# One transformer layer on one core: normalises, up products, a weight load and the tail reordered, idle products added

## The diff under test

- Step 3: the first four up products go ahead of the contexts instead of one, the next three ahead of the output product; ScalarE's GELUs, values and keys of that step are put in the matching order.
- Even steps from 4 on: VectorE's `normalise2(s - 1)` and `normalise1(s + 3)` move from ahead of the turning of the probabilities to behind `low_context`, and `low_part2` and ScalarE's `high_part2` go later too.
- Steps 0 to 2: PE runs 4, 4 and 9 products of ones with ones, whose result nobody reads, ahead of the contexts.
- The load of w2 is issued only when the values of chunk 1 have landed in `v_x`, and behind `prefill(6)`.
- Tail: the normalised chunk 15 is turned by PE and split from PSUM, not by a DMA; in step 15 the eighth up product goes ahead of the output product and `parts(m, 3)` ahead of the residual; the last slice `f` of the last block is taken for all four tiles in a pass of its own.

```diff
@@ -204,6 +204,14 @@
 
             return BANK_FF + 1 if c == 1 else BANK_FF
 
+        def turn2(c):
+
+            return 2 if c == NC - 1 else c
+
+        def bank_turned2(c):
+
+            return BANK_K if c == NC - 1 else BANK_FF
+
         def bank_k(c, g):
 
             return 1 if c == 0 and g == 1 else BANK_K
@@ -295,15 +303,15 @@
                 if live(s + 1):
                     values_placed(s + 1)
                 if s == 0:
+                    prefill(6)
+                    sp.wait_ge(vx_landed[1], 64)
                     sp.dma_start(w12[:, 1, :], w2).then_inc(wff_landed[1], 16)
-                    prefill(6)
                 if live(s + 7):
                     prefill(s + 7)
                 if s >= 3:
                     n2_turned(s - 1)
                 if BY_PE <= s + 3 < NC:
                     n1_turned(s + 3)
-            n2_turned(NC - 1)
             for p in range(2):
                 store(LAST - 1, p)
             for t in range(BT):
@@ -491,9 +499,9 @@
 
             def low_turned2(c):
 
-                dve.wait_ge(n2t_hi, c + 1)
+                dve.wait_ge(n2t_hi, turn2(c) + 1)
                 nc.vector.tensor_tensor(n2_t[:, KT:2 * KT, ring(c):ring(c) + CT],
-                                        ps[:, BANK_FF, :].rearrange("p (k n) -> p k n", k=KT),
+                                        ps[:, bank_turned2(c), :].rearrange("p (k n) -> p k n", k=KT),
                                         n2_t[:, 0:KT, ring(c):ring(c) + CT], ALU.subtract).then_inc(n2t_lo, 1)
 
             def softmax_top(c):
@@ -723,9 +731,6 @@
                     ternary(4)
                 elif n is not None:
                     parts(n, 3)
-                    normalise2(s - 1)
-                    if live(s + 3):
-                        normalise1(s + 3)
                 else:
                     normalise2(s - 1)
                 turn_probs(s)
@@ -757,10 +762,13 @@
                     low_part2(s - 1)
                     statistics1(s + 4)
                 elif n is not None:
+                    normalise2(s - 1)
                     parts(n, 7)
-                    low_part2(s - 1)
+                    if live(s + 3):
+                        normalise1(s + 3)
                     if live(s + 4):
                         statistics1(s + 4)
+                    low_part2(s - 1)
                 else:
                     if live(s + 4):
                         aggregate1(s + 4)
@@ -769,6 +777,7 @@
                     parts(m, 1)
                     if s == NC - 1:
                         parts(m, 2)
+                        parts(m, 3)
                 residual(s)
                 statistics2(s)
                 aggregate2(s)
@@ -778,12 +787,11 @@
                     parts(m, 2)
                 if live(s + 4) and (s == 3 or n is not None):
                     aggregate1(s + 4)
-            parts(LAST - 1, 3)
             parts(LAST - 1, 4)
             normalise2(NC - 1)
             parts(LAST - 1, 5)
-            low_part2(NC - 1)
             parts(LAST - 1, 6)
+            low_turned2(NC - 1)
             parts(LAST - 1, 7)
             finish(LAST - 1, 0)
             finish(LAST - 1, 1)
@@ -893,9 +901,11 @@
 
             def high_turned2(c):
 
-                act_e.wait_ge(n2t_done, c + 1)
+                act_e.wait_ge(n2t_done, turn2(c) + 1)
+                if c == NC - 1:
+                    act_e.wait_ge(up_done, FB * (c // 2 - 1))
                 nc.scalar.activation(n2_t[:, 0:KT, ring(c):ring(c) + CT],
-                                     ps[:, BANK_FF, :].rearrange("p (k n) -> p k n", k=KT), ACT.Copy)\
+                                     ps[:, bank_turned2(c), :].rearrange("p (k n) -> p k n", k=KT), ACT.Copy)\
                     .then_inc(n2t_hi, 1)
 
             def magnitudes(w):
@@ -948,13 +958,13 @@
                     exponentials(s)
                     for f in range(ON_ACT, FB):
                         high_part(n, f)
-                    high_part2(s - 1)
                     if live(s + 1):
                         values(s + 1)
                         keys(s + 1, 0)
                     high_context(s)
                     if live(s + 1):
                         keys(s + 1, 1)
+                    high_part2(s - 1)
                     if live(s + 3):
                         high_part1(s + 3)
                 else:
@@ -966,20 +976,24 @@
                     if s == 3:
                         signs(1)
                     exponentials(s)
-                    if live(s + 1):
+                    if live(s + 1) and s > 3:
                         keys(s + 1, 0)
                         values(s + 1)
                     gelu(m, 0)
                     if s == NC - 1:
                         high_part2(s - 1)
                     gelu(m, 1)
-                    if s == NC - 1:
+                    if s == 3:
+                        values(s + 1)
+                    if s in (3, NC - 1):
                         gelu(m, 2)
                         gelu(m, 3)
                     high_context(s)
+                    if s == 3:
+                        keys(s + 1, 0)
                     if 3 < s < NC - 1:
                         high_part2(s - 1)
-                    if s < NC - 1:
+                    if 3 < s < NC - 1:
                         gelu(m, 2)
                         gelu(m, 3)
                     if live(s + 1):
@@ -997,7 +1011,7 @@
                         nc.scalar.activation(warm[:], ones[:, 0:1], ACT.Exp)
             for f in range(ON_ACT, FB - 1):
                 high_part(LAST - 1, f)
-            high_part2(NC - 1)
+            high_turned2(NC - 1)
             high_part(LAST - 1, FB - 1)
             for f in range(FB):
                 gelu(LAST, f)
@@ -1113,7 +1127,10 @@
                 n = m * FB + f + 1
                 first = ring(2 * m)
                 if f == 0:
-                    if m >= 1:
+                    if m == LAST:
+                        pe.wait_ge(n2t_lo, 3)
+                        pe.wait_ge(n2_landed, 32 * (2 * m - 1))
+                    elif m >= 1:
                         pe.wait_ge(n2_landed, 32 * 2 * m)
                     if m == 0:
                         pe.wait_ge(n2t_lo, 2)
@@ -1152,10 +1169,10 @@
                         last.then_inc(down_done, 1)
 
             pe.wait_ge(ones_ready, 1)
-            def idle(count):
+            def idle(count, bank=BANK_FF + 1):
 
                 for _ in range(count):
-                    mm(ps[:, BANK_FF + 1, 0:P], ones[:], ones[:], True, True)
+                    mm(ps[:, bank, 0:P], ones[:], ones[:], True, True)
 
             idle(WARMUP)
             pe.wait_ge(const_landed, 48)
@@ -1170,11 +1187,11 @@
                 pe.wait_ge(n2_ready, c + 1)
                 if c == 0:
                     pe.wait_ge(n1t_lo, BY_PE)
-                else:
+                elif c == 1:
                     pe.wait_ge(n2t_lo, c)
                 for k in range(KT):
                     for t in range(T):
-                        last = nc.tensor.transpose(ps[:, BANK_FF, k * CT + t * P:k * CT + (t + 1) * P],
+                        last = nc.tensor.transpose(ps[:, bank_turned2(c), k * CT + t * P:k * CT + (t + 1) * P],
                                                    n2[:, t, k * P:(k + 1) * P], id_sb[:])
                 last.then_inc(n2t_done, 1)
 
@@ -1215,6 +1232,9 @@
                         mm(ps[:, BANK_UP + 1, 0:2], ones[:], abs_sum[:], True, True).then_inc(abs_total, 1)
                     if s + 2 < BY_PE:
                         turn_first(s + 2)
+                    if s == 0:
+                        pe.wait_ge(bo_ready, 1)
+                    idle((4, 4, 9)[s], BANK_UP)
                     contexts(s)
                     values(s + 1)
                 elif m is not None:
@@ -1222,7 +1242,7 @@
                         queries(s + 1)
                         keys(s + 1)
                         values(s + 1)
-                    ahead = (1, 5) if live(s + 1) else (4, 7)
+                    ahead = (4, 7) if s == 3 else (1, 5) if live(s + 1) else (4, 8)
                     for f in range(ahead[0]):
                         up(m, f)
                     contexts(s)
@@ -1241,12 +1261,15 @@
                     attn_out(s)
                     down_part(n, range(BT), range(6, FB))
             down_part(LAST - 1, range(BT), range(0, 4))
-            down_part(LAST - 1, range(BT), range(4, FB))
+            down_part(LAST - 1, range(BT), range(4, 5))
+            turn_second(NC - 1)
+            down_part(LAST - 1, range(BT), range(5, FB))
             for f in range(FB):
                 up(LAST, f)
             pe.wait_ge(h1_ready, NC)
             down_part(LAST, range(BT), range(0, 5))
-            down_part(LAST, range(BT), range(5, FB))
+            down_part(LAST, range(BT), range(5, FB - 1))
+            down_part(LAST, range(BT), range(FB - 1, FB))
 
 
```

## The computation

```python
h = take(W.T, x) + b                      # 16 x 256 tokens, width 256
h = h + attn(layernorm(h))                # 16 heads of 16, softmax over 16 positions
h = h + ffn(layernorm(h))

# attn
lin = einsum('sbe,fe->sbf', query, in_proj_weight) + in_proj_bias
q, k, v = ...                             # per head
attn = softmax(einsum('sbd,tbd->bst', q, k) * scale)
ctx = einsum('bst,tbd->sbd', attn, v)
out = einsum('sbe,fe->sbf', ctx, out_proj_weight) + out_proj_bias

# ffn, hidden width 1024; ternary(w) is clip(round(w / mean|w|), -1, 1)
h = einsum('bsd,fd->bsf', x, ternary(W1)) + b1
h = gelu(h)
out = einsum('bsf,df->bsd', h, ternary(W2)) + b2
```

## The kernel as it stood

| | us |
|---|---|
| median of three runs | 299.25 |
| lowest and highest | 299.03, 300.26 |
| the profiled execution, its own time | 298.64 |
| the profiled execution, span of the trace | 296.7 |

### One profiled run, no edit

The page is one execution under the profiler, slowest core; times in us unless marked ns, Lnnn a source line. Parts: engine busy times, 40 slices in busy tenths (PEclk is TensorE's granted clock), DMA queues, the critical chain, the costliest instruction groups (busy, mean ns, idle before and its releaser), DMA issues.

```text
span 296.7 us, 9232 instructions
## 1 busy us (share of the span) xinstructions
PE 268.9 (91%) x3750; PEld 199.7 (67%) x3750; DVE 242.0 (82%) x480; ACT 220.5 (74%) x378; POOL 142.8 (48%) x155
## 2 busy tenths in 40 slices
PE   8996869594996999999999999999999999977996
PEld 8975657373475875787478757885688568634755
DVE  2879878979899689997999789978997699769483
ACT  5544687977778489976998699859995999395290
POOL 2884866794756275747565665244422311132100
PEclk9999988897798999999999999999999999998999
DMA  7646997876696759895959697739473754263502
GB/s 259 135 72 139 240 249 164 145 128 126 118 139 105 144 85 211 132 203 77 194 147 149 144 183 139 146 71 164 127 134 68 124 130 82 48 107 108 110 35 71
DMA packets 52810, 39.69 MB, mean 134 GB/s; under 512 B 31520, under 2 KB 44192, under 8 KB 52512
## 3 DMA queue, kind: packets, MB, share of 16 engines
q0 software_dynamic: 10944, 15.73, 34.9%
q1 hardware_dynamic: 40960, 22.44, 31.7%
q10 hardware_dynamic: 864, 0.93, 0.9%
HBM read 16.28 MB, written 4.19 MB: 69 GB/s over the span
## 4 chain that ended last, share of the span: by engine, by line
PE 37%; DVE 27%; issue 12%; ACT 11%; DMA 6%; POOL 5%; SPq 1%; ACTq 0%; POOLq 0%; DVEq 0%
PE ps L1010 36%; DVE row_max L502 5%; POOL hid L322 4%; DVE shifted L506 3%; ACT k_x L848 3%; DVE prob_t L512 3%; DMA hid<-in_table,idx_sb 3%; DMA hid<-in_rows 3%; DVE w L609 3%; DVE w L613 2%; ACT L877 2%; DVE hid L461 2%; ACT act L877 2%; DVE stats L467 2%; DVE n L442 1%
## 5 line engine op out<-in xcount | busy, mean ns | idle before, releaser
L1010 PE MATMUL ps<-t,w 128*128 128x256 bf16 x512 | 62.8, 281 | 2.2 <-DVE w L613 2.1
L848 ACT ACTIVATE k_x<-ps,cols_sb,k_down 128x256 f32<-128x256 f32 x124 | 59.8, 570 | 2.3 <-PE ps L1010 2.3
L1010 PE MATMUL ps<-n_t,t 128*128 128x512 f16 x256 | 60.4, 386 | 0.1
L322 POOL DMA_INDIRECT hid<-in_table,idx_sb x32 | 52.8, 1651 | 15.2 <-issue 8.2
L1010 PEld LDWEIGHTS ps<-t,w 128*128 128x128 f16 x512 | 51.0, 101 | 11.1 <-DVE w L613 3.0
L877 ACT ACTIVATE act<-ps,cols_sb 128x512 f32<-128x512 f32 x64 | 40.7, 704 | 8.5 <-PE ps L1010 8.4
L613 DVE TENSOR_TENSOR w<-act,w 128x512 f16<-128x512 f32 x64 | 42.8, 681 | 2.5 <-ACT w L885 1.5
L1010 PEld LDWEIGHTS ps<-n_t,t 128*128 128x128 bf16 x256 | 24.6, 99 | 27.9 <-issue 2.3
L338 POOL TENSOR_SCALAR var<-mom 128x2 f32<-128x2 f32 x16 | 4.7, 292 | 79.9 <-DVE mom L473 79.9
L1010 PE MATMUL ps<-n_t,w_hi 128*128 128x256 f16 x256 | 38.5, 273 | 0.3 <-DVE n_t L449 0.3
L1010 PE MATMUL ps<-v_x,prob_t 128*32 128x68 f32 x1024 | 19.7, 229 | 16.6 <-DVE prob_t L512 14.0
(11 more groups left out here) (93 smaller groups left out, 491.8 us busy)
## 6 DMA issues: line engine op xcount, KB each, us to landing
v_x<-v_sb SPq DMA_DIRECT2D x64, 68.0 KB
hid<-in_rows SPq DMA_DIRECT2D x16, 256.0 KB, 4.8
hid<-bo_all POOLq DMA_DIRECT2D x16, 256.0 KB, 6.3
hid<-in_rows POOLq DMA_DIRECT2D x16, 256.0 KB, 4.3
hid<-y POOLq DMA_DIRECT2D x12, 256.0 KB, 6.4
out<-hid SPq DMA_DIRECT2D x12, 256.0 KB, 3.1
w<-in_w SPq DMA_DIRECT2D x2, 1024.0 KB, 7.5
n_t<-n_parts SPq DMA_TRANSPOSE x52, 2.7
```

What stands on the lines that cost most here:

```text
L322: nc.gpsimd.indirect_dma_start(hid[:, tile(c, t)], None, table, bass.IndirectOffsetOnAxis(ap=idx_sb[:, c * T + t:c * T + t + 1], axis=0), ...
L848: last = nc.scalar.activation(k_x[:, c % 2, g, h, :], ps[:, BANK_K, g * CT:(g + 1) * CT], ACT.Identity, bias=cols_sb[:, col:col + 1], scal ...
L1010: return nc.tensor.matmul(o, l, r, start=start, stop=stop)
```

## A guess before measuring

No single engine was to set the pace in steps 1 to 4; from step 5 PE is nearly always busy. Early gain 4.8 us, nothing from step 5, tail 0.5 us slower: 4.3 us off, 295.2 us, range 291.5 to 298.6 us.

## Measured

Change in run time: +1.4%.

| | us |
|---|---|
| after, median of four runs | 304.27 (301.84 to 307.17) |
| before, median of four runs beside it | 299.39 (299.03 to 300.26) |
| ratio after to before | 1.0141, 95% interval 1.0093 to 1.0190 |
| the same two kernels measured again | 301.67 and 298.02, ratio 1.0110, interval 1.0055 to 1.0164 |

The medians are over all runs, while the ratios and their intervals leave out slow executions (here those over 1.5% above the fastest of their kernel, 307.17 us among them), so a ratio is not the quotient of two medians. The change makes the kernel slower by about 1.1 to 1.4%; forecast were 295.2 us and a faster kernel.

A forecast was written before the change was run, and what follows sets the result against it.

The forecast's parts named there:

- no change from step 5 on: Steps 5 on: even steps lose their waits for the probabilities, but the later residual offsets this; credited nothing of 2.4 us.
- a later residual: Even steps: the moved normalises push the residual, hence the next odd step's softmax, back by about 0.5 us.
- 4.8 us by step 5: Steps 1 to 4: gains of about 1, about 1.2, 0.5, then 1.3 plus 0.8 us, making 4.8 us.
- the tail: End of the kernel: a shorter wait for part 3 against transposes, part 7 and bunched additions; 0.5 us slower in sum.
- the early part: Steps 1 to 4, where the change acts first: the forecast gain of 4.8 us.
- part 7: Tail: a wait for part 7, its split now behind the turned chunk on ACT and VectorE; estimate 1.4 us.
- the four transposes: Tail: four transposes now on PE cost an estimated 0.5 us.
- the last four additions bunched: Tail: taking the last f for all four tiles bunches the four final additions, 0.6 us more.
- The wait for part 3: Tail: casting part 3 earlier removes most of the 1.91 us wait.
- The strongest counter-case of the forecast: w2 late 2 us, odd steps 2.5, tail 2, early gain only 3: near 302.5 us; slower by over 0.5% 0.07.

## Review

### Why the prediction was wrong

The main cause of the loss is one chain that the change made late, where the forecast had put the cost at nothing: in even steps the normalised residual `n2`, its low part, and the DMA that transposes it for the next step's up products. In the changed kernel PE waits 9.5 us for this tile in five odd steps, in the kernel before never. The ratio is that of a kernel's time to the time of the kernel before. With only this chain put back it goes from 1.0141 (1.0110 when measured again) to 0.9861, and every such wait is gone.

- **The forecast of no change from step 5 on failed.** The step read the moved normalises as a matter of VectorE only: they leave the way of the probabilities, they push the residual back. Their reader was not looked at. `normalise2(s - 1)` of an even step is read by the up products of step `s + 1`, through a split on two engines and a DMA. In the kernel before the second transpose of step 6 went out at 132.2 us and the up product of step 7 began at 138.3 us. With a landing of 3.3 us this is 2.8 us of slack. The move takes about 2 us of it, counted from the scores of the next step (2.1 us ahead of them before, 0.1 us after).
- **The lateness alone was not the whole price.** In step 7 of the changed kernel the up product could have begun at 139.3 us, 4.5 us behind the second transpose; the 3.3 to 4.1 us of before would have been in time. It landed after 7.4 us, and GpSimd's down bias, which waits for the same `n2`, had meanwhile held back gathers and output bias behind it by 7.7 us, so that four transfers stood around the transposes. That this traffic makes the landing longer fits the runs, but no run shows how. With the gathers alone moved ahead of that wait, the transposes still late, the waits fell from 9.5 to 5.0 us, nearly all of it where gathers had been moved, and the kernel took 298.33 us, a ratio of 0.9960. With the gathers alone made late in the kernel before and the transposes on time, nothing was lost (1.0023), though the landing grew clearly in only one step there. In steps 5, 9 and 11 it takes both, slack used up and a longer landing: by the times of the two profiles either alone would have been borne. In step 7 a landing of 7.4 us would have cost 1.3 us even on time, since the up product began 6.1 us behind the transpose in the kernel before. How much of the longer landing the late biases make was not tried; in the steps without gathers the second transpose landed in 4.4 to 4.6 us, before in 2.4 to 2.7.
- **Step 15 pays most.** Its up products come right behind the scores, with no queries, keys and values between, since there is no chunk 16. PE could begin at 261.7 us, 1.1 us behind the second transpose at 260.6 us, which landed after 4.6 us: 3.55 us of wait. Here lateness alone would cost: in the kernel before the transpose landed, in 2.4 us, just as PE came to it, and the same landing would have left 1.3 us of wait. PE's later wait for the probabilities (1.3 us before, gone after) covers only part of it, and the 16 products behind the wait took 5.23 us against 3.63.
- **The gain in the even steps was real, and nothing pushed it back.** I had set the waits that leave against a later residual, which should delay the softmax of odd steps by 0.5 us. With `normalise2` in its old place and `normalise1` late, steps 6, 8, 10 and 12 take 14.93 to 15.04 us against 15.4, odd ones 15.34 as before: 1.9 us from the scores of step 5 to those of step 15.
- **The early steps gained less than forecast, and unevenly.** I had credited 4.8 us by step 5: 1 us in step 1, 1.2 in step 2, 0.5 in step 3 and 2.1 in step 4 for the normalises that leave. With the whole move put back, thus without the 2.1 us, the rest of the change gave 296.81 against 298.46 us, 1.65 us; the sum had 2.2 (2.7 early, 0.5 lost in the tail). Three profiles have all of the early part, two have none of it.
- **Where the early part went.** Step 1 takes 11.2 to 11.3 us in every profile but that of before (12.4), also with w2 loaded at its old place, so this gain is not the change's. Steps 3 and 4 together take 39.5 to 40.2 us with the change and 41.6 and 42.6 without, where 2.6 us less had been forecast. The gain stands in step 3 more than in step 4: with the normalises put back the scores of step 4 start 2.1 us earlier than before, but the contexts wait 2.84 us for the turned probabilities and start at 92.82 us, before at 92.83. Step 2 takes 12.7, 14.2 and 17.0 us with the change and 13.7 and 15.1 without. By the scores of step 5 this makes 96.9, 98.7 and 102.0 us against 101.4 and 102.2, thus 2.6 us in the mean, 2.2 below the forecast; the 102.0 is the profile of the changed kernel above.
- **Idle products can hold work back.** In that profile PE began its nine idle products in step 2 behind a wait of 3.09 us for the magnitudes of w2, at a granted clock of 0.50; they took 4.19 us and held the contexts back by 1.6 us, though the probabilities were ready. ScalarE came late to these magnitudes because VectorE had waited 3.87 us for a gather to land (1.26 us in the kernel before, none in two other profiles). How much of the early part is w2's new place and how much the idle products was not tried.
- **The tail was nearly right.** From the scores of step 15 to the last addition it is 38.9 us before and 38.6 with the move put back, where I had 0.5 us slower. The parts of that sum all show: a wait of 1.07 us for part 7 behind the turned chunk (1.4 forecast), the four transposes with 0.66 us together (0.5), and the last four additions bunched, which end 0.8 us behind the last product and not 0.5. The wait for part 3 fell from 1.91 to 0.95 us, by half and not by most.

The strongest counter-case of the forecast, 302.5 us, named w2 late, the residual's delay in the odd steps and the tail. The measured times (304.27 and 301.67 us) are near it by luck: the odd steps did lose, but at the up products that wait for a DMA, not at the softmax. A small slip of the sum besides: 4.3 us off 299.25 us are 294.95 us, not 295.2.

The two intervals of the changed kernel and the range of its runs, 299.5 to 307.2 us, are wide against the 1% at stake. The wide range fits waits that depend on how long a DMA takes to land, but no run separates that from other causes.

### What to carry to other kernels

Before work is moved later on an engine with idle time, follow its result to the reader that is farthest away, through splits and DMAs, and write down the slack there; then list what other queues wait for the same result, since their transfers come late with it and fall on the transfer that now has no slack. Two operations moved together for one gain need not cost the same: here one moved alone kept the gain in the even steps and the other made all the loss.
Idle products that keep PE's clock up are free only where the wait that they fill is sure to be there, and where PE comes to them at a high clock; otherwise they hold back work that is ready, here by 1.6 us.

### What the runs showed of the hardware

A pair of transposing DMAs (128 partitions, 16-bit) landed in 2.3 to 4.1 us in the even steps of the kernel before and in 4.4 to 7.7 us in those of the changed kernel. Nine idle products, two passes each, took 2.25 us at full clock and 4.19 us right behind a wait of PE of 3.09 us, at a granted clock of 0.50. The length of the wait does not settle it: behind waits of 2.05 and 2.02 us in two other profiles they took 3.86 us (0.55) and 2.25 us (1.00). The changed kernel:

```profile
54.02 0.59 PE L1024 MATMUL ps<-abs_sum,ones 128*128 128x2 f32 x2 [3.09 <-ACT act L913]
...
54.47 4.19 PE L1024 MATMUL ps<-ones 128*128 128x128 f32 x18
58.59 1.70 PE L1024 MATMUL ps<-v_x,prob_t 128*32 128x68 f32 x52
```

In the profile with only `normalise2` put back, where that wait was absent:

```profile
51.56 2.25 PE L1024 MATMUL ps<-ones 128*128 128x128 f32 x18
54.38 1.17 PE L1024 MATMUL ps<-v_x,prob_t 128*32 128x68 f32 x64 [0.57 <-DVE prob_t L520]
```
